# Room for all rows at each expert: gating, ranks and scatter row group by row group

**Profiler page.** One profiled execution on the slowest core, in us unless ns is written; L12 is line 12 of the kernel. 1 busy time (PEld: TensorE's weight loads), 2 busy tenths in 40 slices (PEclk: granted clock), 3 DMA queues, 4 the chain that ended last, 5 costly groups with the idle time before them and its releaser, 6 DMA issues. The chain is left out here.

```text
span 1397.5 us, 22732 instructions
## 1 busy us (share of the span) xinstructions
PE 1005.3 (72%) x5633; PEld 699.7 (50%) x5634; DVE 1036.8 (74%) x4149; ACT 772.8 (55%) x1284; POOL 460.4 (33%) x414
## 2 busy tenths in 40 slices
PE   2799998467777777777777489999994500299990
PEld 1455554366666666666666374444442500166660
DVE  5757777989999999999999928788796810044443
ACT  1567775467777777777777146655660100155540
POOL 0000000475665566556656000000000167355550
PEclk9899999589999999999999679999997555599995
DMA  5289996900000000000000220000001411222216
GB/s 162 94 325 377 393 383 265 153 1 0 0 0 0 0 0 0 0 0 0 0 0 0 65 57 1 1 0 1 0 1 63 120 44 51 59 68 74 75 51 186
DMA packets 73057, 107.19 MB, mean 77 GB/s; under 512 B 6384, under 2 KB 52272, under 8 KB 73008
## 3 DMA queue, kind: packets, MB, share of 16 engines
q1 hardware_dynamic: 59952, 92.90, 20.2%
q0 software_dynamic: 4608, 9.51, 1.9%
q10 hardware_dynamic: 8448, 4.20, 1.0%
HBM read 85.43 MB, written 21.15 MB: 76 GB/s over the span
## 5 line engine op out<-in xcount | busy, mean ns | idle before, releaser
L613 POOL TENSOR_TENSOR work<-work 128x512 f32<-128x512 f32 x240 | 302.8, 1273 | 207.0 <-ACT work L570 202.4
L654 DVE SCALAR_TENSOR_TENSOR work<-ps,work 128x128 f32<-128x128 f32 x928 | 282.5, 343 | 0.2 <-issue 0.2
L540 PE MATMUL ps<-ident,work 128*128 128x128 f32 x960 | 153.7, 290 | 155.1 <-ACT work L579 151.1
L548 PE MATMUL ps<-wz,work 128*128 128x128 f32 x1920 | 246.3, 281 | 3.5 <-DVE X L670 2.2
L548 PEld LDWEIGHTS ps<-wz,work 128*128 128x128 f32 x1920 | 232.7, 195 | 7.3 <-issue 2.5
L1000 PE MATMUL ps<-work 128*128 128x512 f32 x512 | 223.3, 596 | 3.8 <-DVE work L1074 3.8
L679 DVE BATCH_NORM_STATS2 ps<-work 128x6 f32<-128x128 f32 x960 | 216.5, 288 | 3.7 <-ACT work L579 3.7
L570 ACT ACTIVATE work<-work 128x512 f32<-128x512 f32 x240 | 150.8, 630 | 103.4 <-DVE work L654 82.2
L540 PEld LDWEIGHTS ps<-ident,work 128*128 128x128 f32 x960 | 102.7, 143 | 200.0 <-ACT work L579 116.5
L1074 DVE SCALAR_TENSOR_TENSOR work<-work,FF 128x1024 f32<-128x1024 f32 x128 | 162.4, 1282 | 33.4 <-PE ps L1000 26.0
L316 PE MATMUL ps<-work,conn 128*128 128x385 bf16 x1024 | 174.4, 330 | 7.2 <-DVE conn L385 5.6
(11 more groups left out here) (218 smaller groups left out, 1081.3 us busy)
## 6 DMA issues: line engine op xcount, KB each, us to landing
work<-in_adj_dram SPq DMA_DIRECT2D x128, 512.0 KB, 5.8
xs_d<-work SPq DMA_DIRECT2D x5, 1040.0 KB, 16.6
work<-xs_d SPq DMA_DIRECT2D x40, 130.0 KB, 2.2
mask<-in_L_ffn_w_dram SPq DMA_DIRECT2D x2, 2048.0 KB, 11.4
mask<-y_d ACTq DMA_DIRECT2D x16, 256.0 KB, 5.5
x_d<-X SPq DMA_DIRECT2D x1, 2048.0 KB, 9.0
h_d<-work SPq DMA_DIRECT2D x1, 2048.0 KB, 8.7
out_dram<-X SPq DMA_DIRECT2D x8, 256.0 KB, 5.4
```

Of the source, the lines that this page charges most:

```text
L540: last = pe.transpose(ps[:, 4 + g % 2, b * P:(b + 1) * P], sN[:, g % 4, b, :], ident[:, :])
L548: last = pe.matmul(ps[:, g % 4, b * D:(b + 1) * D], sT[:, g % 4, b, :], wz[:, :], start=True, stop=True)
L613: pool.tensor_tensor(hN[:, rows(g), :], hN[:, rows(g), :], tN[:, g % 2, :, :], ALU.add).then_inc(g_ready, 1)
L654: ins = dve.scalar_tensor_tensor(hN[:, g * GB + b, :], ps[:, g % 4, b * D:(b + 1) * D], y, c100, ALU.mult, ALU.add)
```

**Starting point.**

- time, median of 3: 1395.92 us (1395.09 to 1398.03)
- the profiled execution's own time: 1399.24 us
- its span: 1397.5 us
- mean granted TensorE clock: 0.897
- PE / DVE / ACT / POOL busy: 1005.3 / 1036.8 / 772.8 / 460.4 us

**Reference program.**

```python
def _L1_ffn_ref(x, gate_w, gate_b, w1, w2, w3):      # x: layer-normed, 4096 x 128
    logits = einsum('bsd,de->bse', x, gate_w) + gate_b          # 16 experts
    probs = softmax(logits)
    top_probs, top_idx = top_k(probs, 2)
    top_probs = top_probs / sum(top_probs)
    dispatch = sum(one_hot(top_idx, 16) * top_probs[..., None], axis=-2)
    h1 = einsum('bsd,edh->bseh', x, w1)               # 128 -> 256
    h2 = einsum('bsd,edh->bseh', x, w2)
    hidden = silu(h1) * h2
    expert_out = einsum('bseh,eho->bseo', hidden, w3) # 256 -> 128
    return einsum('bseo,bse->bso', expert_out, dispatch)
...
    x = x + _L0_gnn_ref(_layernorm(x), adj, ...)      # attention over adj
    x = x + _L0_ffn_ref(_layernorm(x)[None], ...)[0]  # 30 iterations
    x = x + _L1_gnn_ref(_layernorm(x), adj, a)
    x = x + _L1_ffn_ref(_layernorm(x)[None], ...)[0]
```

**Change tried.** Each expert gets 4096 slots of `xs_d` (18 rooms of 4096 in all, before 10,240 slots), so a pair's slot is its expert's room plus its running rank, and no count of later rows is needed. Logits, choice, one-hot, rank product, weights and slots are computed group by group, the running totals carried in `base`; GpSimd scatters a group's eight blocks when its slots are there. The copy of the rows for the second choice moves from GpSimd to ScalarE. After the last group the expert and the first slot of each of the 80 tiles are computed; SyncE reads the slot into a register and loads one tile per transfer. TensorE reads the expert numbers one at a time, two tiles ahead, in a step list that is unrolled. Output rows past the real ones are dropped by a bounds check.

```diff
-        SLOTS_E = 2 * N + 16 * P
+        ROOM = N
+        SLOTS_E = 18 * ROOM
...
-        hot = m([K, NB, NE], BF16, 2)
-        tot = m([NE, KB], F32, 4)
-        cum = m([NE, KB], F32, 4)
-        one_row = m([NE * KB], F32, 4)
+        hot = m([NG, GK + 1, NE], BF16, 2)
...
                 for g in range(NG):
-                    pool.wait_ge(y_ready, g + 1)
-                    pool.tensor_copy(rows_k[:, 1, g * GB:(g + 1) * GB, 0:D],
-                                     rows_k[:, 0, g * GB:(g + 1) * GB, 0:D]).then_inc(twin, 1)
-                pool.wait_ge(pchain, 1 + K)
-                pool.wait_ge(twin, NG)
-
-                pool.wait_ge(slot_ready, 1)
-                for k in range(K):
-                    for b in range(NB):
-                        pool.indirect_dma_start(
-                            out=xs_d, out_offset=bass.IndirectOffsetOnAxis(
-                                ap=slot[:, k * NB + b:k * NB + b + 1], axis=0),
-                            in_=rows_k[:, k, b, :], in_offset=None).then_inc(scattered, 16)
+                    pool.wait_ge(twin, g + 1)
+                    pool.wait_ge(weighed, g + 1)
+                    pool.wait_ge(slot_ready, g + 1)
+                    for k in range(K):
+                        for b in range(GB):
+                            pool.indirect_dma_start(
+                                out=xs_d, out_offset=bass.IndirectOffsetOnAxis(
+                                    ap=slot[:, g, k * GB + b:k * GB + b + 1], axis=0),
+                                in_=rows_k[:, k, g * GB + b, :], in_offset=None).then_inc(scattered, 16)
                 pool.wait_ge(scattered, KB * 16)
...
+                def rank(g):
+                    pe.wait_ge(hot_ready, g + 1)
+                    if g >= 2:
+
+                        pe.wait_ge(slot_ready, g - 1)
+                    pe.matmul(ps[:, 4 + g % 2, 0:(GK + 1) * NE], before, hot[:, g, :, :].rearrange("p m e -> p (m e)"),
+                              start=True, stop=False)
+                    for m_ in range(GK):
+                        last = pe.matmul(ps[:, 4 + g % 2, (m_ + 1) * NE:(GK + 1) * NE].rearrange(
+                                             "p (m e) -> p m e", e=NE), ones_bf[:, :],
+                                         hot[:, g, m_:m_ + 1, :].broadcast_to([P, GK - m_, NE]),
+                                         start=False, stop=(m_ == GK - 1))
+                    last.then_inc(rank_psum, 1)
+
+                for g in range(NG + 3):
                     if g < NG:
-                        pe.wait_ge(y_ready, g + 1)
-                        if g >= 2:
-
-                            pe.wait_ge(yT_ready, g - 1)
-                        for b in range(GB):
-                            last = pe.transpose(ps[:, g % 2, b * P:(b + 1) * P], Y[:, g * GB + b, :], ident[:, :])
-                        last.then_inc(yT_psum, 1)
-                    if g >= 1:
-                        pe.wait_ge(yT_ready, g)
-                        if g >= 3:
-
-                            pe.wait_ge(logit_taken, g - 2)
-                        for b in range(GB):
-                            k = (g - 1) * GB + b
-                            last = pe.matmul(ps[:, 2 + (g - 1) % 2, k * NE:(k + 1) * NE],
-                                             yT[:, (g - 1) % 2, b * P:(b + 1) * P], gw,
-                                             start=True, stop=True)
-                        last.then_inc(logit_psum, 1)
-                pe.wait_ge(before_ok, 1)
-                for k in range(K):
-                    pe.wait_ge(hot_ready, k + 1)
-                    h_k = hot[:, k, :, :].rearrange("p b e -> p (b e)")
-                    pe.matmul(ps[:, 4 + k, :], before, h_k, start=True, stop=True)
-                    pe.matmul(ps[:, 6 + k, :], ones_bf[:, :], h_k, start=True, stop=True).then_inc(rank_psum, 1)
+                        turn(g)
+                    if 1 <= g <= NG:
+                        score(g - 1)
+                    if g >= 3:
+                        rank(g - 3)
...
+                def double(g):
+                    act.wait_ge(y_ready, g + 1)
+                    act.activation(rows_k[:, 1, g * GB:(g + 1) * GB, 0:D], rows_k[:, 0, g * GB:(g + 1) * GB, 0:D],
+                                   ACT.Copy).then_inc(twin, 1)
+
+                def open_gap(g):
+                    act.wait_ge(gap_ready, g + 1)
+                    act.activation(pw[:, g % 2, 1, :], pw[:, g % 2, 0, :], ACT.Exp).then_inc(ratio, 1)
+
+                for g in range(NG + 2):
+                    if g < NG:
+                        take_turned(g)
+                        double(g)
+                    if g >= 2:
+                        open_gap(g - 2)
...
+                def choose(g):
...
+                    blocks = slice(g * GB, (g + 1) * GB)
+                    if g >= 2:
+                        dve.wait_ge(weighed, g - 1)
+                    dve.tensor_tensor(pw[:, g % 2, 0, :], top[:, blocks, 1], top[:, blocks, 0],
+                                      ALU.subtract).then_inc(gap_ready, 1)
+                    ch.done()
+                    ch.link(dve.tensor_copy(idx[:, g % 2, :, :], top_i[:, blocks, 0:K].rearrange("p b k -> p k b")))
+                    dve.tensor_tensor(hot[:, g, 0:GK, :],
+                                      idx[:, g % 2, :, :].rearrange("p k b -> p (k b)").unsqueeze(2).broadcast_to(
+                                          [P, GK, NE]),
+                                      iota_e.unsqueeze(1).broadcast_to([P, GK, NE]), ALU.is_equal).then_inc(hot_ready, 1)
+
+                def weigh(g):
+                    blocks = slice(g * GB, (g + 1) * GB)
+                    dve.wait_ge(ratio, g + 1)
+                    ch.link(dve.tensor_scalar(pw[:, g % 2, 0, :], pw[:, g % 2, 1, :], 1.0, None, ALU.add))
+                    ch.link(dve.reciprocal(rows_k[:, 0, blocks, D + 1], pw[:, g % 2, 0, :]))
+                    dve.tensor_tensor(rows_k[:, 1, blocks, D + 1], pw[:, g % 2, 1, :], rows_k[:, 0, blocks, D + 1],
+                                      ALU.mult).then_inc(weighed, 1)
+
+                def allot(g):
+                    dve.wait_ge(rank_psum, g + 1)
+                    ranks = ps[:, 4 + g % 2, 0:(GK + 1) * NE].rearrange("p (m e) -> p m e", e=NE)
+                    ch.link(dve.tensor_tensor(place, ranks[:, 0:GK, :], base.unsqueeze(1).broadcast_to([P, GK, NE]),
+                                              ALU.add))
+                    ch.add(dve.tensor_tensor(base, base, ranks[:, GK, :], ALU.add))
+                    ch.link(dve.tensor_tensor(place, place, hot[:, g, 0:GK, :], ALU.mult))
+                    ch.link(dve.tensor_reduce(slot_f, place, AX_X, ALU.add))
+                    dve.tensor_copy(slot[:, g, :], slot_f).then_inc(slot_ready, 1)
+
                 dve.wait_ge(iota_ok, 2)
-                for k in range(K):
-                    dve.tensor_tensor(hot[:, k, :, :], idx[:, k, :].unsqueeze(2).broadcast_to([P, NB, NE]),
-                                      iota_e.unsqueeze(1).broadcast_to([P, NB, NE]), ALU.is_equal).then_inc(hot_ready, 1)
-                dve.wait_ge(ratio, 1)
-                ch.link(dve.tensor_scalar(v_col, pw[:, 1, :], 1.0, None, ALU.add))
-                ch.link(dve.reciprocal(pw[:, 0, :], v_col))
-                ch.link(dve.tensor_tensor(pw[:, 1, :], pw[:, 1, :], pw[:, 0, :], ALU.mult))
-                ch.add(dve.tensor_copy(rows_k[:, :, :, D + 1], pw[:, :, :]))
-
-                dve.wait_ge(rank_psum, K)
-                for k in range(K):
-                    ch.add(dve.tensor_copy(tot[:, :, k * NB:(k + 1) * NB],
-                                           ps[:, 6 + k, :].rearrange("p (b e) -> p e b", e=NE)))
-                ch.done()
-                ch.link(dve.tensor_reduce(n_e, tot, AX_X, ALU.add))
-
+                ch.link(dve.tensor_scalar(room0, iota_e, float(ROOM), None, ALU.mult))
+                ch.link(dve.tensor_copy(base, room0))
+                for g in range(NG + 1):
+                    if g < NG:
+                        choose(g)
+                    if g >= 1:
+                        weigh(g - 1)
+                        allot(g - 1)
...
-                flat = lambda v_: v_.rearrange("p e k -> p (e k)")
-                ch.link(dve.tensor_tensor_scan(flat(cum), one_row, flat(tot), 0.0, ALU.mult, ALU.add))
-                ch.link(dve.tensor_tensor(cum, cum, tot, ALU.subtract))
-                ch.link(dve.scalar_tensor_tensor(off_e, t_s, float(P), cum[:, :, 0], ALU.mult, ALU.subtract))
-                ch.link(dve.tensor_tensor(cum, cum, off_e.unsqueeze(2).broadcast_to([P, NE, KB]), ALU.add))
-                for k in range(K):
-                    ch.add(dve.tensor_tensor(place[:, k, :, :], ps[:, 4 + k, :].rearrange("p (b e) -> p b e", e=NE),
-                                             cum[:, :, k * NB:(k + 1) * NB].rearrange("p e b -> p b e"), ALU.add))
-                ch.done()
```

(179 more changed lines are left out.)

3 lines of the change are left out of this document (1 added, 2 removed).

**Predicted.** The prediction took two serial queues as the bound: GpSimd's scatter, waiting for all rows' slots, then TensorE's expert tiles with gaps at round starts. Sum: 1395.9 - 25 - 3 = 1368 us; range 1353 to 1388.

**Outcome.** Change in run time: -2.5%.

| | before | after |
|---|---|---|
| time, median | 1395.72 us (4 runs) | 1361.33 us (1359.96 to 1362.01, 4 runs) |
| the profiled execution's own time | 1399.24 us | 1361.09 us |
| its span | 1397.5 us | 1359.3 us |
| mean granted TensorE clock | 0.897 | 0.909 |

The ratio is 0.9745, 95% interval 0.973 to 0.9759: 34.4 us less by the medians. The two spans differ by 38.2 us, more than the medians, as the profiled execution of before took 3.5 us more than its median.

The account below looks back on a forecast made before the run.

Parts of the forecast that it names:

- the first term: Ahead of the expert tiles: scattering begins after one row group's gating instead of all 4096 rows; gain 25 us.
- The scatter's start: First scatter to issue near 1097 us instead of 1122.6, 6 to 8 us after the first logits.
- GpSimd stays fed: During scattering: eight scatters per group, 10.1 us, against some 5 us of VectorE work, so GpSimd ends near 1178.
- The expert stage: Expert tiles on TensorE: round gaps go, 80 single register loads come; booked as minus 3 us.
- the gaps at the four round starts: TensorE between rounds of expert tiles: gaps vanish, 4 x 1.6, about 6 us, and some cold-clock time.
- 80 single reads: TensorE, one register load per expert tile: under 0.1 us each, up to 8 us if none is hidden.
- The rival, a read latency that the queue can't hide: TensorE's expert tiles: 0.6 us on each of 80 gives 48 us back, 1419 us; chance of slower 0.11.
- The fills: 36 instead of 5, some 200 us inside the long stage whose transfers are idle; cost near zero.

**Why the prediction held, and which term was mis-sized.**

The forecast was 1368 us (1353 to 1388), from 25 us for an earlier scatter and 3 us in the expert stage. Measured were 1361.33 against 1395.72 us. The main cause is the first term: GpSimd's 64 scatters, one per 1.27 us, now begin while later row groups are still being gated; with them held back until the last group the kernel gives back 19.5 of its 34.4 us. The forecast gain, 28 us, was too small because both terms were, the second by more: 29.5 us at the first scatter where 25 were booked, and 10 in the expert stage where 3 were.

**The scatter's start: right, a little small.** The first scatter was expected near 1097 us in place of 1122.6 and issued at 1093.1; the last near 1178 and issued at 1174.4. With one wait added, so that the scatter begins only when all groups have their slots, the kernel took 1380.8 us, 19.5 more, and its stretch from the last normalised block to the first scatter grew from 7.0 to 29.2 us. Of the 29.5 us by which the first scatter comes sooner, 22.2 are therefore the overlap. The rest is the rank arithmetic in its new form, without the scans and products over 1024 elements (3.6 us), the copies moved from GpSimd to ScalarE (2.2 us), and what lay ahead of the block (1.6 us, some 0.85 of it a fill of 1024 elements that became one of 16, the rest no more than executions differ by). The copies had not been booked: beside GpSimd's copies VectorE's normalising operations of 128x128 took 402 ns on average, and in the kernel before with only these copies moved to ScalarE 342. The Trainium skill, SBUF — State Buffer, "SBUF: two separate sides", describes VectorE and GpSimd as sharing a pair of ports, which a VectorE operation of certain kinds or a GpSimd operation holds for its whole length while the other is blocked; ScalarE never waits there. These two numbers agree.

**GpSimd stays fed: right.** The 63 steps between scatters took 81.2 us, against 80.3 before. The 1.0 us more lies where VectorE works on 1280 elements with two inputs beside them: the two scatters that start during such an operation took 1.41 and 1.83 us in place of 0.96. The same section of the Trainium skill has a VectorE operation with two SBUF inputs hold the shared ports against a GpSimd operation that reads SBUF, as the scatter does for its slot numbers; the trace agrees in direction, and no run takes the two apart.

**The expert stage: the mis-sized step.** Booked were 6 us and "some cold-clock time" for the gaps at the four round starts, less up to 8 us for 80 single reads, net 3. Measured were 10. The term that was too small is that of the round starts: they had cost 14.3 us (the sum of the steps between tiles above 1.635 us). The gaps are 7.3 us of it, one of 1.63 us and three of 1.88; tiles at the 1.2 GHz level behind three of the four gaps are some 5, for which the sum had no figure; the rest is in the first steps behind the gaps at either clock. The single reads cost 0.05 us per tile, 3.7 us in all, within what was booked. That this came out is luck in part, as the price had been got by dividing the gap by 19 values, which is the wrong unit: the same 19 values read in two instructions, 3 and 16, made the gap 4.28 us in place of 1.24 and the kernel 1385.2 us in place of 1362.5. The trace of after shows no gap at the single reads, issued two tiles ahead of their use; that it is the reading ahead that hides them is likely but not shown, as no run reads singly at the place of use. The kernel before with this part of the change alone (step list unrolled, single reads ahead) took 1385.1 us, 10.2 less than before, so it needs nothing of the rest.

**Loop or read: both are needed for the whole cost.** With the loop kept and no numbers read (every tile then uses expert 0's weights) the kernel took 1381.8 us and the round starts cost nothing. With one read per round and no loop, 6.6 of the 14.3 us stayed, and from first to last transposed tile it was 136.5 us, against 143.9 before and 134.0 after. So the read alone leaves a gap of 1.24 to 1.29 us at full clock; in the loop the gap is 1.63 or 1.88 us, and the slower clock followed at three of the four. Whether the loop's jump or the address of the read, which the loop takes from its counter, makes the gap longer stays open.

**The rival, a read latency that the queue can't hide, 1419 us:** it did not come for reads two tiles ahead. Something like it is real where a round starts: a second read there, in a row with the first, cost 17 to 23 us more over the four round starts.

**The fills: right.** 36 of them ran from 250 to some 445 us at 204 GB/s, and the engines' busy times in that stretch are those of before to 0.02 us in a window of 50.

**What to carry to other kernels.**

A total that later stages need only as an offset can be replaced by room for the worst case, and then the longest serial queue behind it can start with the first group; look for what that queue waits on last, and price the extra room by the stage whose transfers are idle. Look at how registers that address operands are read: here one read per tile, two tiles ahead, showed no gap and cost 0.05 us, one read of 19 values left a gap of 1.24 us and two in a row 3.2 to 4.3, so count instructions and their places, not values. Before booking a gap on TensorE by its length, look at the granted clock of the tiles behind it.

**What the runs showed of the hardware.**

- Behind gaps of 1.24 to 1.32 us between busy stretches TensorE's granted clock stayed at 1.00, in two kernels with four such gaps each. Behind the gaps of 1.63 to 1.88 us of before it went to 0.50 (1.2 in place of 2.4 GHz) in three cases of four, and behind one of 1.88 us it stayed at 1.00 (in the kernel with only the copies moved, three of four again): the length of a gap alone does not decide. At gaps of 3.2 to 4.3 us it fell in all eight. The Trainium skill, TensorE: Matmul & The Clock Gate, "Part 1: The HAM clock gate", calls the throttled rate the default that activity releases; that the clock fell around pauses and came back once products ran again agrees with it.
- One instruction on TensorE that reads 19 values into registers leaves a gap of 1.24 to 1.29 us, two of 19 leave 3.2 to 3.3, one of 3 and one of 16 leave 4.1 to 4.3; single reads with work queued around them show 0.05 us each.
- A loop's jump on TensorE, with products on both sides and no read beside it, shows no gap at all: every step between tiles was 1.63 or 1.64 us across it.
- GpSimd's indirect scatter of 128 rows takes 0.96 us, and 1.41 and 1.83 us when started beside a VectorE operation with two inputs of 1280 elements.
- Transfers of 204 GB/s to DRAM beside a layer that keeps VectorE 99.6% busy change nothing that shows in it (VectorE busy 49.80 us of 50, without them 49.79).
